# An audio tower's product-key experts: quads of a tile in two bursts over two PSUM banks, their diagonal blocks copied in 8 operations

## The chip, the cores and the metric

One Trainium2 chip, one of its cores. The metric is the device time of one execution in microseconds; lower is better.

## The reference

`x` is 32 clips of 40000 samples. Each clip is padded and cut into 313 frames of 128, and three stages follow, all in fp32:

```python
h = einsum('bfh,kh->bfk', frames, D)            # DCT, D is 128x128
y = layernorm(h); h = h + softmax(y @ y.T) @ y   # attention over the 313 frames of a clip
y = layernorm(h); h = h + product_key_ffn(y)
```

The last one is a layer of experts chosen by product keys. For each token and each of 8 heads, a query of 64 is normalised, scored against two sets of 64 keys, and the best 16 of each set are taken; the 256 sums of the pairs are ranked again, the best 16 stay, and their softmax gives weights. A chosen pair names one expert by the *sum* of its two places, so that only experts 0 to 126 occur. The output is the sum over heads and chosen experts of weight times gelu(hidden . down[e]) times up[e].

## The kernel before, in words

The kernel takes two clips at a time (16 pairs, `k`), 626 tokens, in five tiles of 128 tokens each (80 tiles; the last of a pair overlaps its neighbour). Work is written out in slots: a slot is a tile `t` (0 to 4) and a quarter `p` (0 to 3), and `drive` walks every engine through the slots in the same order. In slot (k, t, p) an engine first does `slot(k, t, p)`, the steps of the tiles in flight, then `front(k + 1, t, p)`, a share of the DCT, the attention and the projections of the next pair. In the text below t3 is "the slot" of t = 3, all four quarters. Every engine runs its own list in order; semaphores alone tie them.

A tile passes through the slots with a lag. Lag -1: its scores `SC` (TensorE, L483 and L484) and the copy `sraw` (ScalarE, L714). Lag 0: VectorE looks for the best 16 of each of 16 rows of 64 scores (L1023 to L1035). Lag 1: VectorE ranks the candidates (L1075 to L1084). Lag 2: GpSimd makes the weights and the experts' numbers, `Yw` and `Ye` (L886), and in quarter 3 TensorE transposes them into the PSUM tiles `EB` and `U` (`rows`, L490 and L494). Lag 3: ScalarE makes `hi` from `EB` (quarter 0, L674), VectorE `lo`, and the one-hot tiles `alpha` and `beta` (L1042 to L1054); TensorE and ScalarE take the weights apart into three bf16 parts `wp` by turns (L689, then L501, L717, L501, L720), and GpSimd multiplies them onto `beta`: `bw` (quarter 3, L894). Lag 4: the quads. Lag 5: GpSimd adds the blocks (`ws`, L851), multiplies by the gelu (`G`), ScalarE sets them in a block diagonal (`Gd`), TensorE multiplies by the experts' rows (`FO`, L522 and L523), ScalarE copies (`ofin`, L727), and SyncE stores.

The quads are what the change touches. A quad is four tokens; one matmul pair of 128x48 (L534) scatters the weights of four tokens over the experts, and of the 128 x 48 result only four diagonal blocks of 32 partitions are wanted. A tile has 32 quads. Before, each quarter does eight of them, 16 matmuls, into one bank of PSUM, `QB[p % 2]`, 384 of its 512 columns; ScalarE then copies the four diagonal blocks, 32 partitions x 96 columns each (L734), into `WD`. `FO` lies in the last 128 columns of the second bank.

```python
                    bank = QB[p % 2]
                    after(pe, s["wd_full"], 4 * (n - 4) + p - 1)
```

Steps of the next pair that the prediction names: `v3` on VectorE (L985) waits in t3 for the statistics `VAR` (TensorE, L449 and L450), which are issued behind quarter 2; `sq`, the squares (ScalarE, L656), in t2 and t3, for which the matmuls of L440 wait by turns; `hidT` and `stdT` (L661 to L666) in quarter 0 of t4, for which the scores wait; the transposes and the DCT of the pair after next behind quarter 3 of t4, with twelve ScalarE operations; the exponentials `E` (L631) behind quarter 3 of t0 and quarter 0 of t1; the squares of `h2c` (L596) behind quarter 0 of t2.

Of the kernel before, what the change touches and what calls it, by code (L numbers as in the profile page):

```python
# [12 lines left out]
ACT = mybir.ActivationFunctionType  # L13
# [8 lines left out]
NT = 5  # L22
# [45 lines left out]
def after(eng, sem, value):  # L68

    if isinstance(value, int) and value <= 0:  # L70
        return
    eng.wait_ge(sem, value)


def exists(k, t, lag):

    return not isinstance(k, int) or 0 <= NT * k + t - lag < NTILES


def build(nc, x, Wq, bq, ln_g, ln_b, keys0, keys1, down, up, ident_d, dct_d, indc_d, sel_d, row8_d, sel3_d, out):  # L80
# [4 lines left out]
    with ctx:  # L85
# [3 lines left out]
        def pb(name, shape):  # L89
            return ctx.enter_context(nc.psum_tensor(name, shape, F32))  # L90
# [137 lines left out]
        U = pb("U", [128, 512])  # L228
        EB = pb("EB", [128, 512])
        STE = EB[:, 0:256]  # L230
        QB = [pb(f"QB{i}", [128, 512]) for i in range(2)]
        FO = QB[1][:, 384:512]
        FB = [pb(f"FB{i}", [128, 512]) for i in range(2)]

# [137 lines left out]
        def _(pe):  # L372
# [130 lines left out]
            def slot(k, t, p):  # L503
                n = NT * k + t
                if p == 0 and t == NT - 1 and exists(k, 0, 0):
                    inner(k)
                if p == 1 and exists(k, t, -1):
                    k1, t1 = (k, t + 1) if t < NT - 1 else (k + 1, 0)
                    scores(k1, t1)
                if p == 1 and exists(k, t, 3):  # L510
                    pe.wait_ge(s["w1_full"], n - 2)
                    less(RING[(t - 3) % NT], 0).then_inc(s["rest1_full"], 1)
                if p == 2 and exists(k, t, 3):
                    pe.wait_ge(s["w2_full"], n - 2)
                    less(RING[(t - 3) % NT], 1).then_inc(s["rest2_full"], 1)
                if p == 3 and exists(k, t, 5):

                    after(pe, s["wd_full"], 4 * (n - 4) + 2 if exists(k, t, 4) else 4 * NTILES)
                    pe.wait_ge(s["gd_full"], n - 4)
                    pe.wait_ge(res_full[RING[t]], 16 * ring_use(k - 1, t) + 16)  # L520
                    for y in range(NY):
                        mm(FO, Gd[:, y, :], upR[:, y, :], start=(y == 0), stop=False)  # L522
                    mm(FO, ident[:], res[:, RING[t], :], start=False, stop=True).then_inc(s["fo_full"], 1)  # L523
                if exists(k, t, 4):
                    buf = RING[(t - 4) % NT]
                    if p == 0:
                        pe.wait_ge(s["alpha_full"], n - 3)
                        pe.wait_ge(s["bw_full"], n - 3)
                    bank = QB[p % 2]
                    after(pe, s["wd_full"], 4 * (n - 4) + p - 1)  # L530
                    bwv = bw[:, buf, :, :].rearrange("p s (a g q) -> p s a g q", a=2, g=NG)
                    for u in range(8):
                        for a in range(2):
                            last = mm(bank[:, 48 * u:48 * u + 48], alpha[:, buf, a, :, 8 * p + u],  # L534
                                      bwv[:, :, a, :, 8 * p + u], start=(a == 0), stop=(a == 1))
                    last.then_inc(s["quads_full"], 1)
                if p == 3 and exists(k, t, 2):
                    after(pe, s["lo_full"], n - 2)
                    pe.wait_ge(s["y_full"], n - 1)
                    rows(Ye, identb, STE, True).then_inc(s["eb_full"], 1)  # L540
                    after(pe, s["w3_full"], n - 2)
                    rows(Yw, ident, U[:, 0:256], False).then_inc(s["st_full"], 1)
# [33 lines left out]
        def _(act):  # L576
# [91 lines left out]
            def slot(k, t, p):  # L668
# [49 lines left out]
                if p == 2 and exists(k, t, 3):  # L718
                    act.wait_ge(s["rest2_full"], n - 2)
                    A(wp[:, RING[(t - 3) % NT], 2, :], U[:, 0:256], ACT.Copy).then_inc(s["w3_full"], 1)  # L720
                if exists(k, t, 4):
                    act.wait_ge(s["quads_full"], 4 * (n - 4) + p + 1)
                if p == 3 and exists(k, t, 5):
                    buf = RING[t]
                    act.wait_ge(s["fo_full"], n - 4)
                    act.wait_ge(out_stored[buf], 16 * ring_use(k - 1, t) + 16)
                    A(ofin[:, buf, :], FO, ACT.Copy).then_inc(s["fin_full"], 1)  # L727
                if exists(k, t, 4):
                    if p == 0:
                        after(act, s["ws_steps"], 2 * (n - 5))  # L730
                    blocks = QB[p % 2][:, 0:384].rearrange("p (u s g) -> p s u g", u=8, g=NG)
                    for g in range(NG):
                        r = slice(32 * g, 32 * g + 32)
                        last = A(WD[r, RING[(t - 4) % NT], :, 8 * p:8 * p + 8], blocks[r, :, :, g], ACT.Copy)  # L734
                    last.then_inc(s["wd_full"], 1)

            def late(t, p):
# [16 lines left out]
        def _(pool):  # L754
# [91 lines left out]
            def slot(k, t, p):  # L846
                n = NT * k + t
                if p == 0 and exists(k, t, 5):
                    pool.wait_ge(s["wd_full"], 4 * (n - 4))
                    wd = WD[:, RING[t], :, :]  # L850
                    tt(ws[:], wd[:, 0:NY, :], wd[:, NY:2 * NY, :], ALU.add).then_inc(s["ws_steps"], 1)  # L851
                    pool.wait_ge(s["ws_steps"], 2 * (n - 5) + 1)
                    tt(ws[:], ws[:], wd[:, 2 * NY:3 * NY, :], ALU.add).then_inc(s["ws_steps"], 1)
                    pool.wait_ge(s["ws_steps"], 2 * (n - 5) + 2)
                    pool.wait_ge(s["gl_full"], k)
                    tt(G[:], ws[:], GL[:, :, t, :], ALU.mult).then_inc(s["g_full"], 1)
# [31 lines left out]
                if p == 3 and exists(k, t, 3):  # L888
                    buf = RING[(t - 3) % NT]
                    pool.wait_ge(s["w3_full"], n - 2)  # L890
                    pool.wait_ge(s["beta_full"], n - 2)
                    after(pool, s["quads_full"], 4 * (n - 4))
                    for i in range(3):
                        last = tt(bw[:, buf, NY * i:NY * i + NY, :], beta[:, buf, :, :],  # L894
                                  wp[:, buf, i, :].unsqueeze(1).to_broadcast([128, NY, 256]), ALU.mult)
                    last.then_inc(s["bw_full"], 1)
# [6 lines left out]
        def _(dve):  # L903
# [103 lines left out]
            def slot(k, t, p):  # L1007
# [29 lines left out]
                if p == 1:  # L1037
                    digits, sums = exists(k, t, 3), exists(k, t, 2)
                    old = RING[(t - 3) % NT]
                    if digits:  # L1040
                        dve.wait_ge(s["his_full"], n - 2)
                        V.scalar_tensor_tensor(out=lo[:], in0=STE, scalar=BASE, in1=hi[:, 0, :], op0=ALU.add, op1=ALU.subtract  # L1042
                                               ).then_inc(s["lo_full"], 1)
                        after(dve, s["quads_full"], 4 * (n - 4))
                        h8 = hi[:].rearrange("p c (m q) -> p c m q", q=NQ)
                        a8 = alpha[:, old, :, :, :].rearrange("p a (g c x) q -> p c (a g) x q", g=NG, c=NS)
                        for xx in range(NX // NS):
                            last = V.tensor_scalar(a8[:, :, :, xx, :], h8, BASE + float(NY * xx), None, ALU.is_equal)  # L1048
                        last.then_inc(s["alpha_full"], 1)
# [127 lines left out]
```

## Time and profile before

| | us |
|---|---|
| median of 3 runs (lowest, highest) | 2089.96 (2086.35, 2092.89) |
| the profiled execution, its own time | 2086.75 |
| its span | 2084.9 |
| busy VectorE / TensorE / GpSimd / ScalarE | 1924.9 / 1702.7 / 1561.5 / 1214.0 |
| mean granted clock of TensorE | 0.772 |

VectorE begins its first tile at 92.3 us and its last at 2001.1 us, 79 tiles later; what lies before are the weights and the first pair's stages, what lies behind the last tiles' later lags. DMA moves 25 MB in all and is of no account. PE is TensorE, DVE VectorE, ACT ScalarE, POOL GpSimd; L534 is line 534 of the kernel above. A row of the timeline has the start in us from the span's start, the duration, the engine, the line, and in brackets how long the engine sat idle before it and what ended that.

### The profile page before, as it was taken

The page shows a single profiled execution, that of the slowest core. Times are in us where ns is not written, and L with a number is a line of the kernel's source. Part 1 is how long each engine was busy: PE and PEld are TensorE (multiplying, and loading weights), DVE is VectorE, ACT ScalarE, POOL GpSimd, SP SyncE. Part 2 cuts the span into 40 slices and gives each one's busy share as a digit, 9 for nine tenths or more (in the row PEclk, how much of TensorE's full clock was granted, in tenths as well). Part 3 has the DMA queues.
Part 4 walks back from the last instruction along what each step waited for, and adds up shares of the span by engine and source line. Part 5 has one row for each costly group of instructions (what it writes and reads, how often), then busy time and mean ns, then how long its engine had stood idle before and what let it go on. Part 6 is the DMA issues. An engine that isn't in the chain of part 4 may idle for free.

```text
span 2084.9 us, 49107 instructions
## 1 busy us (share of the span) xinstructions
PE 1702.7 (82%) x11935; PEld 1301.7 (62%) x11935; DVE 1924.9 (92%) x15878; ACT 1214.0 (58%) x3835; POOL 1561.5 (75%) x2561
## 2 busy tenths in 40 slices
PE   5567888878888888888888888888888888798766
PEld 3335576756767676675667667576665767567556
DVE  3299999999999999999999999999999999999992
ACT  3345656666565656656566665666665566665454
POOL 2238787886868788686878868778777878878765
PEclk9676878778777877887788678778867887787666
DMA  1000000000000000000000000000000000000000
GB/s 35 13 9 2 19 7 8 19 7 19 7 19 7 7 19 9 19 7 18 7 6 19 9 17 8 13 13 6 19 7 18 9 13 13 6 13 9 7 6 11
DMA packets 46676, 24.93 MB, mean 12 GB/s; under 512 B 4955, under 2 KB 46116, under 8 KB 46390
## 3 DMA queue, kind: packets, MB, share of 16 engines
q1 hardware_dynamic: 46390, 21.80, 3.8%
q8 instruction: 96, 1.57, 0.3%
q14 instruction: 190, 1.56, 0.2%
HBM read 11.52 MB, written 10.26 MB: 10 GB/s over the span
## 4 chain that ended last, share of the span: by engine, by line
PE 43%; DVE 23%; ACT 18%; POOL 10%; issue 5%; SPq 0%; another core or an unknown queue 0%; DMA 0%; POOLq 0%; DVEq 0%; ACTq 0%
PE QB L534 9%; PE FB L449 5%; PE SC L483 5%; ACT WD L734 4%; PE FB L440 4%; PE QB L522 4%; DVE alpha L1048 4%; DVE idx L1032 3%; DVE idx L1035 3%; DVE hrest L1026 3%; PE FB L429 3%; ACT hi L674 3%; PE FB L421 2%; POOL sa L764 2%; PE FB L397 2%
## 5 line engine op out<-in xcount | busy, mean ns | idle before, releaser
L894 POOL TENSOR_TENSOR bw<-beta,wp 128x1024 bf16<-128x1024 bf16 x240 | 508.0, 2147 | 121.3 <-ACT wp L720 121.3
L534 PE MATMUL QB<-bw,alpha 128*128 128x48 bf16 x5120 | 554.1, 277 | 32.2 <-issue 32.2
L534 PEld LDWEIGHTS QB<-bw,alpha 128*128 128x128 bf16 x5120 | 522.1, 151 | 69.9 <-issue 60.9
L734 ACT ACTIVATE WD<-QB 32x96 f32<-32x96 f32 x1280 | 307.0, 240 | 77.6 <-PE QB L534 66.1
L1048 DVE TENSOR_SCALAR alpha<-hi 128x1024 bf16<-128x1024 bf16 x640 | 276.0, 503 | 0.0
L483 PE MATMUL SC<-WK,hidT 128*128 128x512 f32 x320 | 228.8, 805 | 50.2 <-ACT stdT L666 36.3
L1032 DVE FIND_INDEX8 idx<-vals,sraw 128x8 uint32<-128x64 f32 x1280 | 250.9, 219 | 0.0
L1035 DVE FIND_INDEX8 idx<-vals,hrest 128x8 uint32<-128x64 f32 x1280 | 250.5, 219 | 0.0
L1026 DVE MATCH_REPLACE8 hrest<-vals,sraw 128x64 f32<-128x64 f32 x1280 | 249.6, 207 | 0.0
L842 POOL TENSOR_TENSOR ci<-idxf 128x64 f32<-128x64 f32 (+3 forms) x400 | 124.0, 345 | 121.2 <-DVE beta L1054 121.1
L727 ACT ACTIVATE ofin<-QB 128x128 f32<-128x128 f32 x80 | 22.2, 277 | 282.3 <-PE QB L534 279.6
L842 POOL TENSOR_TENSOR cs<-vs 128x64 f32<-128x64 f32 (+3 forms) x400 | 172.5, 467 | 6.3
L886 POOL TENSOR_TENSOR Ye<-ci,m 128x432 bf16<-128x432 f32 x80 | 174.8, 2186 | 0.0
L1023 DVE MAX8 vals<-sraw 128x8 f32<-128x64 f32 x1280 | 169.1, 208 | 0.0
L1030 DVE MAX8 vals<-hrest 128x8 f32<-128x64 f32 x1280 | 167.2, 207 | 0.0
L483 PEld LDWEIGHTS SC<-WK,hidT 128*128 128x128 f32 x320 | 72.9, 247 | 110.9 <-issue 54.4
L714 ACT ACTIVATE sraw<-SC 128x1024 f32<-128x1024 f32 x80 | 83.0, 1037 | 99.8 <-PE SC L484 99.0
L440 PE MATMUL FB<-hidTn,WcT 128*128 128x313 f32 x256 | 112.1, 589 | 34.2 <-ACT sq L656 23.4
L522 PE MATMUL QB<-upR,Gd 128*128 128x128 f32 x640 | 134.6, 378 | 4.5 <-issue 4.2
L674 ACT ACTIVATE hi<-EB,cdig 128x256 bf16<-128x256 f32 x320 | 124.9, 475 | 22.8 <-PE EB L494 21.7
L501 PE MATMUL U<-wp,minusb 128*128 128x256 bf16 x160 | 51.0, 319 | 103.1 <-ACT wp L717 71.7
L522 PEld LDWEIGHTS QB<-upR,Gd 128*128 128x128 f32 x640 | 123.6, 284 | 9.1 <-issue 7.7
(206 smaller groups left out, 3999.2 us busy)
## 6 DMA issues: line engine op xcount, KB each, us to landing
res<-h_scratch SPq DMA_DIRECT2D x80, 64.0 KB, 1.8
xin<-in_x SPq DMA_DIRECT2D x32, 128.0 KB
h_scratch<-h2n SPq DMA_DIRECT2D x32, 128.0 KB
out<-ofin SPq DMA_DIRECT2D x64, 64.0 KB, 1.5
h_scratch<-h2n SPq DMA_DIRECT2D x32, 28.5 KB
out<-ofin SPq DMA_DIRECT2D x16, 57.0 KB
xin<-in_x SPq DMA_DIRECT2D x32, 28.0 KB
xin<-in_x SPq DMA_DIRECT2D x32, 0.2 KB
```

The source lines that it names most:

```text
L440: mm(bank[:, 0:NF], WcT[:, 128 * c:128 * c + 128], hidTn[:, NF * b:NF * b + NF], start=True, stop=True).then_inc(f_full[c % 2], 1)
L483: mm(SC[:, cols], hidT[:, START[t1]:START[t1] + 128], WK[:, cols], start=True, stop=False)
L522: mm(FO, Gd[:, y, :], upR[:, y, :], start=(y == 0), stop=False)
L534: last = mm(bank[:, 48 * u:48 * u + 48], alpha[:, buf, a, :, 8 * p + u], bwv[:, :, a, :, 8 * p + u], start=(a == 0), stop=(a == 1))
L674: last = A(hi[:, c, :], STE, ACT.Identity, bias=cdig[:, c:c + 1])
L734: last = A(WD[r, RING[(t - 4) % NT], :, 8 * p:8 * p + 8], blocks[r, :, :, g], ACT.Copy)
L842: last = tt(o, a0, a1, ALU.add)
L894: last = tt(bw[:, buf, NY * i:NY * i + NY, :], beta[:, buf, :, :], wp[:, buf, i, :].unsqueeze(1).to_broadcast([128, NY, 256]), ALU.mult)
L1026: V.match_replace(rest[i], vals[:, buf, i, 0:8], raw[i], -1e30).then_inc(chain, 1)
L1032: V.max_index(idx[:, buf, i, 0:8], vals[:, buf, i, 0:8], raw[i]).then_inc(chain, 1)
L1035: last = V.max_index(idx[:, buf, i, 8:16], vals[:, buf, i, 8:16], rest[i])
L1048: last = V.tensor_scalar(a8[:, :, :, xx, :], h8, BASE + float(NY * xx), None, ALU.is_equal)
```

## The change

The two banks become one tile `QBB` of 1024 columns. The quads of a tile come in two bursts, in quarters 0 and 2, of 16 quads each: eight in the first bank, eight in the second. ScalarE copies after each burst four blocks of 32 x 192 columns, over both banks. `wd_full` and `quads_full` count two per tile in place of four. `FO` (quarter 3) still lies in the second bank; it waits for the second copy of its slot, and the first burst of a slot waits for the `ofin` of the slot before. ScalarE no longer waits for quads in front of `ofin`.

```diff
-        QB = [pb(f"QB{i}", [128, 512]) for i in range(2)]
+        QBB = pb("QBB", [128, 1024])
+        QB = [QBB[:, 512 * i:512 * i + 512] for i in range(2)]
...
                 if p == 3 and exists(k, t, 5):
-                    after(pe, s["wd_full"], 4 * (n - 4) + 2 if exists(k, t, 4) else 4 * NTILES)
+                    after(pe, s["wd_full"], 2 * (n - 4) + 2 if exists(k, t, 4) else 2 * NTILES)
...
-                if exists(k, t, 4):
+                if p in (0, 2) and exists(k, t, 4):
                     buf = RING[(t - 4) % NT]
                     if p == 0:
                         pe.wait_ge(s["alpha_full"], n - 3)
                         pe.wait_ge(s["bw_full"], n - 3)
-                    bank = QB[p % 2]
-                    after(pe, s["wd_full"], 4 * (n - 4) + p - 1)
+                        after(pe, s["fin_full"], n - 5)
+                    after(pe, s["wd_full"], 2 * (n - 4) + p // 2)
...
-                    for u in range(8):
+                    for u in range(16):
+                        at = 512 * (u // 8) + 48 * (u % 8)
                         for a in range(2):
-                            last = mm(bank[:, 48 * u:48 * u + 48], alpha[:, buf, a, :, 8 * p + u],
+                            last = mm(QBB[:, at:at + 48], alpha[:, buf, a, :, 8 * p + u],
                                       bwv[:, :, a, :, 8 * p + u], start=(a == 0), stop=(a == 1))
...
-                if exists(k, t, 4):
-                    act.wait_ge(s["quads_full"], 4 * (n - 4) + p + 1)
+                if p in (0, 2) and exists(k, t, 4):
+                    act.wait_ge(s["quads_full"], 2 * (n - 4) + p // 2 + 1)
...
-                    blocks = QB[p % 2][:, 0:384].rearrange("p (u s g) -> p s u g", u=8, g=NG)
+                    blocks = QBB[:].rearrange("p (b c) -> p b c", b=2)[:, :, 0:384].rearrange(
+                        "p b (u s g) -> p s b u g", u=8, g=NG)
                     for g in range(NG):
                         r = slice(32 * g, 32 * g + 32)
-                        last = A(WD[r, RING[(t - 4) % NT], :, 8 * p:8 * p + 8], blocks[r, :, :, g], ACT.Copy)
+                        last = A(WD[r, RING[(t - 4) % NT], :, 8 * p:8 * p + 16].rearrange("p s (b u) -> p s b u", b=2),
+                                 blocks[r, :, :, :, g], ACT.Copy)
                     last.then_inc(s["wd_full"], 1)
```

GpSimd's and VectorE's waits on the two semaphores have their constants halved. The lines of the changed kernel stand one to three further down (the quads at L536, the copies at L737).

How the order moves, at the three places of which the prediction speaks. First TensorE in slot t3, from the first correction of `wp` (writes `U`) to the statistics of the next pair (`FB<-indc,sq`). Before:

```order
L501 MATMUL U<-wp,minusb 128x256 [waits w1_full]
L534 MATMUL QB<-bw,alpha 128x48 [waits wd_full]
L534 MATMUL QB<-bw,alpha 128x48 x15
L501 MATMUL U<-wp,minusb 128x256 [waits w2_full]
L534 MATMUL QB<-bw,alpha 128x48 [waits wd_full]
L534 MATMUL QB<-bw,alpha 128x48 x15
L449 MATMUL FB<-indc,sq 128x24 [waits wb_steps,sq_full]
```

And with the change:

```order
L502 MATMUL U<-wp,minusb 128x256 [waits w1_full]
L502 MATMUL U<-wp,minusb 128x256 [waits w2_full]
L536 MATMUL QBB<-bw,alpha 128x48 [waits wd_full]
L536 MATMUL QBB<-bw,alpha 128x48 x31
L450 MATMUL FB<-indc,sq 128x24 [waits wb_steps,sq_full]
```

Two bursts of 16 stood ahead of the statistics behind the first correction, each behind one correction; now one of 32 stands there, and another, in quarter 0, has taken the place of 16.

Second TensorE in slot t4, from the second correction of `wp` to `EB`, past `FO` (`QB<-upR,Gd`). Before:

```order
L501 MATMUL U<-wp,minusb 128x256 [waits w2_full]
L534 MATMUL QB<-bw,alpha 128x48 [waits wd_full]
L534 MATMUL QB<-bw,alpha 128x48 x15
L522 MATMUL QB<-upR,Gd 128x128 [waits res_full2,gd_full,wd_full]
L522 MATMUL QB<-upR,Gd 128x128 x3
L523 MATMUL QB<-res,ident 128x128
L534 MATMUL QB<-bw,alpha 128x48 [waits wd_full]
L534 MATMUL QB<-bw,alpha 128x48 x15
L490 MATMUL EB<-identb,Ye 128x128 [waits y_full,lo_full]
```

And with the change:

```order
L502 MATMUL U<-wp,minusb 128x256 [waits w2_full]
L536 MATMUL QBB<-bw,alpha 128x48 [waits wd_full]
L536 MATMUL QBB<-bw,alpha 128x48 x31
L523 MATMUL QBB<-upR,Gd 128x128 [waits res_full2,gd_full,wd_full]
L523 MATMUL QBB<-upR,Gd 128x128 x3
L524 MATMUL QBB<-res,ident 128x128
L491 MATMUL EB<-identb,Ye 128x128 [waits y_full,lo_full]
```

The burst that stood between `FO` and `EB` has gone ahead of `FO`, and `wd_full`, for which `FO` waits, now counts the copy of the burst right ahead of it.

Third ScalarE in the same slot, from the copy of the second part `wp` to the first transposed tile of the pair after next. Before:

```order
L717 ACTIVATE wp<-U 128x256 [waits rest1_full]
L734 ACTIVATE WD<-QB 32x12x8 [waits quads_full]
L734 ACTIVATE WD<-QB 32x12x8 x3
L720 ACTIVATE wp<-U 128x256 [waits rest2_full]
L734 ACTIVATE WD<-QB 32x12x8 [waits quads_full]
L734 ACTIVATE WD<-QB 32x12x8 x3
L709 ACTIVATE GL<-E 128x640 [waits g_full,gelu_full]
L727 ACTIVATE ofin<-QB 128x128 [waits out_stored2,fo_full,quads_full]
L734 ACTIVATE WD<-QB 32x12x8 x4
L604 ACTIVATE xT<-FB 128x313 [waits f0_full]
L604 ACTIVATE xT<-FB 128x313 [waits f1_full]
```

And with the change:

```order
L719 ACTIVATE wp<-U 128x256 [waits rest1_full]
L722 ACTIVATE wp<-U 128x256 [waits rest2_full]
L737 ACTIVATE WD<-QBB 32x12x16 [waits quads_full]
L737 ACTIVATE WD<-QBB 32x12x16 x3
L711 ACTIVATE GL<-E 128x640 [waits g_full,gelu_full]
L729 ACTIVATE ofin<-QBB 128x128 [waits out_stored2,fo_full]
L606 ACTIVATE xT<-FB 128x313 [waits f0_full]
L606 ACTIVATE xT<-FB 128x313 [waits f1_full]
```

The copy between the two parts of `wp` and the one behind `ofin` are gone; the one that is left there has twice the columns.

## Rows read from the trace of the kernel before

**Rows 1.** Part 1 of the page: busy us, share of the span, instructions.

```profile
PE 1702.7 (82%) x11935; PEld 1301.7 (62%) x11935; DVE 1924.9 (92%) x15878; ACT 1214.0 (58%) x3835; POOL 1561.5 (75%) x2561
```

**Rows 2.** Stretches: us; busy PE, PEld, DVE, ACT, POOL; PEclk; DMA share; GB/s.

```profile
1001.50:1018.60 17.10, 15.59 (x129) 12.83 (x129) 17.07 (x135) 12.11 (x37) 13.78 (x19) 1.00 0.03 10
1018.60:1028.80 10.20, 10.20 (x56) 10.15 (x56) 9.18 (x89) 0.00 (x0) 6.40 (x11) 0.50 0.00 0
...
300.00:1900.00 1600.00, 1365.27 (x9661) 1047.73 (x9662) 1557.07 (x12881) 981.65 (x3114) 1265.74 (x2064) 0.78 0.04 12
```

**Rows 3.** Waits of VectorE, 140 to 1950 us: total, times, longest.

```profile
DVE lo L1042 <- ACT hi L674: 23.0, 25, 2.1
DVE v L985 <- PE FB L450: 16.7, 14, 1.8
```

**Rows 4.** Waits of TensorE, 300 to 1900 us: the one for GpSimd.

```profile
PE EB L490 <- POOL Ye L886: 24.8, 13, 3.6
```

**Rows 5.** Timeline of TensorE, slot t3: start, duration, instructions, [idle before].

```profile
1005.50 1.77 PE L534 MATMUL QB<-bw,alpha 128*128 128x48 bf16 x16
...
1009.86 1.32 PE L440 MATMUL FB<-hidTn,WcT 128*128 128x313 f32 x4 [1.51 <-ACT sq L656]
...
1014.97 1.74 PE L534 MATMUL QB<-bw,alpha 128*128 128x48 bf16 x16
1016.53 1.01 PE L449 MATMUL FB<-indc,sq 128*128 128x24 f32 x8
...
1018.88 1.88 PE L449 MATMUL FB<-indc,sq 128*128 128x24 f32 x8
...
1025.28 2.05 PE L522 MATMUL QB<-upR,Gd 128*128 128x128 f32 x8
```

**Rows 6.** Groups by line, ScalarE: busy us, mean ns of one, idle before.

```profile
L734 ACT ACTIVATE WD<-QB 32x96 f32<-32x96 f32 x1280 | 307.0, 240 | 77.6 <-PE QB L534 66.1
...
L720 ACT ACTIVATE wp<-U 128x256 bf16<-128x256 f32 x80 | 30.6, 383 | 74.1 <-PE U L501 72.5
...
L727 ACT ACTIVATE ofin<-QB 128x128 f32<-128x128 f32 x80 | 22.2, 277 | 282.3 <-PE QB L534 279.6 <-PE QB L523 2.6
```

**Rows 7.** Timeline of ScalarE, slots t3 and t4.

```profile
1008.28 0.98 ACT L734 ACTIVATE WD<-QB 32x96 f32<-32x96 f32 x4
1009.29 0.93 ACT L656 ACTIVATE sq<-FB,bqc 128x313 f32<-128x313 f32 x2
...
1035.92 0.99 ACT L734 ACTIVATE WD<-QB 32x96 f32<-32x96 f32 x4
1036.93 0.73 ACT L661 ACTIVATE hidT<-hidTn 128x626 f32<-128x626 f32 x1
```

**Rows 8.** Timeline of VectorE, end of slot t3 and slot t4.

```profile
1025.48 0.20 DVE L985 TENSOR_SCALAR v<-FB 128x40 f32<-128x40 f32 x1 [1.02 <-PE FB L450]
...
1032.11 0.42 DVE L1042 SCALAR_TENSOR_TENSOR lo<-EB,hi 128x256 bf16<-128x256 f32 x1 [0.76 <-ACT hi L674]
```

**Rows 9.** Timeline of TensorE, slot t4.

```profile
1032.47 1.78 PE L534 MATMUL QB<-bw,alpha 128*128 128x48 bf16 x16
...
1046.06 2.02 PE L522 MATMUL QB<-upR,Gd 128*128 128x128 f32 x8
```

**Rows 10.** Timeline of TensorE, slots t0, t1 and t2.

```profile
1066.65 2.02 PE L522 MATMUL QB<-upR,Gd 128*128 128x128 f32 x8
...
1071.81 0.27 PE L490 MATMUL EB<-identb,Ye 128*128 128x128 bf16 x2 [1.19 <-POOL Ye L886]
...
1097.27 1.10 PE L522 MATMUL QB<-upR,Gd 128*128 128x128 f32 x8
...
1099.97 0.29 PE L490 MATMUL EB<-identb,Ye 128*128 128x128 bf16 x2
...
1102.83 1.73 PE L534 MATMUL QB<-bw,alpha 128*128 128x48 bf16 x16 [0.86 <-issue]
...
1124.02 0.29 PE L490 MATMUL EB<-identb,Ye 128*128 128x128 bf16 x2
```

More of the change, by code:

```diff
@@ L727, in slot @@
                     A(ofin[:, buf, :], FO, ACT.Copy).then_inc(s["fin_full"], 1)
-                if exists(k, t, 4):
+                if p in (0, 2) and exists(k, t, 4):
                     if p == 0:
                         after(act, s["ws_steps"], 2 * (n - 5))
-                    blocks = QB[p % 2][:, 0:384].rearrange("p (u s g) -> p s u g", u=8, g=NG)
+                    blocks = QBB[:].rearrange("p (b c) -> p b c", b=2)[:, :, 0:384].rearrange(
+                        "p b (u s g) -> p s b u g", u=8, g=NG)
                     for g in range(NG):
                         r = slice(32 * g, 32 * g + 32)
-                        last = A(WD[r, RING[(t - 4) % NT], :, 8 * p:8 * p + 8], blocks[r, :, :, g], ACT.Copy)
+                        last = A(WD[r, RING[(t - 4) % NT], :, 8 * p:8 * p + 16].rearrange("p s (b u) -> p s b u", b=2),
+                                 blocks[r, :, :, :, g], ACT.Copy)
                     last.then_inc(s["wd_full"], 1)
@@ L848, in slot @@
                 if p == 0 and exists(k, t, 5):
-                    pool.wait_ge(s["wd_full"], 4 * (n - 4))
+                    pool.wait_ge(s["wd_full"], 2 * (n - 4))
                     wd = WD[:, RING[t], :, :]
@@ L891, in slot @@
                     pool.wait_ge(s["beta_full"], n - 2)
-                    after(pool, s["quads_full"], 4 * (n - 4))
+                    after(pool, s["quads_full"], 2 * (n - 4))
                     for i in range(3):
@@ L1043, in slot @@
                                                ).then_inc(s["lo_full"], 1)
-                        after(dve, s["quads_full"], 4 * (n - 4))
+                        after(dve, s["quads_full"], 2 * (n - 4))
                         h8 = hi[:].rearrange("p c (m q) -> p c m q", q=NQ)
```

## The prediction

> **What bounds the kernel now.** I read the busy shares first: VectorE works 92% of the span, TensorE 82%, GpSimd 75%, ScalarE 58% [rows 1]. Halving ScalarE's copies of diagonal blocks therefore takes work from the engine with the most room. Then the stretches: between 300 and 1900 us VectorE is busy 1557 of 1600 us [rows 2], so one more microsecond is worth something only where VectorE waits. Its waits between 140 and 1950 us are two [rows 3]: 23.0 us in front of `lo`, for ScalarE's `hi`, and 16.7 us in front of `v3`, for TensorE's statistics (L449, L450), 14 times 1.2 us. So VectorE is the bound, but one with less than 3 us of waits per pair of clips (five tiles). The question is what stands right behind it. TensorE's own waits tell: the only slack that it takes from VectorE and GpSimd between 300 and 1900 us is 24.8 us for `Ye`, 13 times 1.9 us, once per pair [rows 4], and, in some pairs, a short one for `bw`. All its other waits are for ScalarE, which mostly waits for TensorE. The loop TensorE, ScalarE, TensorE thus has some 2 us per pair to spare, and the change must be read on that loop.
>
> **The counts.** TensorE's matmuls stay the same (16 per burst four times, or 32 twice). A burst of 16 takes 1.56 us to the next instruction and 1.74 us to its last result (the rows at 1014.97 and 1016.53, and the duration of the first) [rows 5]; 32 take 3.1 and 3.3 us. ScalarE: 1280 copies of 32x96 at 240 ns become 640 of 32x192. No row has that size; 128x128 out of the same banks takes 277 ns and 128x256 383 ns [rows 6]. The value between them at 192 columns is 330 ns, which I take; the ends are 277 and 383. Four in a row cost 0.98 us now [rows 7] and 1.34 us then, so ScalarE has 2 x 1.34 in place of 4 x 1.0 us per tile, 1.3 us less. That saving itself is worth nothing: ScalarE idles 42% of the span, and its freed time is spent waiting for TensorE. By the Trainium skill (ScalarE: Activation LUTs, What ACT_TABLE_LOAD costs) a copy takes 186 ns + 0.833 ns per column, less 93 ns of overlap behind another, an estimate of 0.79 us for four of today's and 1.10 us for four of the new. The trace has 0.98 for today's, so the rule is low here; by it three of the waits below would each be 0.24 us shorter, and the sum 10 us lower.
>
> **What moves.** I follow one pair of clips. "t3" is the slot whose VectorE mark is at 1001.5 us, then t4, t0, t1, t2. I count how much later TensorE starts `EB` (L490), the last matmuls of each slot, than it does now.
>
> t3. The double burst starts at 1005.50 and is complete 3.3 us later, at 1008.8; ScalarE, which copies the first blocks now at 1008.28, starts at 1008.85 and needs 0.35 us more, so the squares (L656) move from 1009.29 to 1010.2 [rows 7], 0.9 us. TensorE's L440 waits for them already [rows 5], and everything behind it moves by 0.8 to 0.9. Then the fourth burst now stands ahead of the statistics: +1.56. L449 starts 2.4 us later than 1016.53, and it runs without a pause to 1025.28. **VectorE's wait for `v3`, now 1.02 us [rows 8], becomes 3.2 to 3.4 us.** After `FO` the burst no longer follows, so `EB` moves by 0.8 only.
>
> t4. The double burst starts at 1032.47 + 0.8 [rows 9] and is complete at 1036.6, where ScalarE begins its copy at 1035.92 now; the copy comes 0.7 us later, takes 0.35 us longer, and `hidT`, `stdT`, the scores, `sraw` and the second correction `wp` queue behind it [rows 7]: +1.05 in place of +0.8. Now the third and fourth quarter run, and then `FO` (L522) waits for the copy of them, since it lies in the second bank: 0.2 us until the result is there plus 1.34. **Now it starts right behind the burst, at 1046.06 [rows 9]; then TensorE stands still for 1.6 us.** `EB` is 2.6 us late. Everything in front of the next `hi` (two transposes, the DCT, ScalarE's twelve operations on it) is as late, and so is `hi`. What is gained by there being no copy between `EB` and `hi` (a block of 0.98 us) shows only where nothing else stands between: VectorE's wait of 0.76 us at t4 [rows 8] goes, as VectorE comes 2.2 us late there itself.
>
> t0. The second burst's 1.56 us used to fill a wait for `wp`, so moving it costs nothing; the stop at `FO` costs 1.6 us again, plus 0.3 for the longer copy. Against this stands the wait for `Ye`, 1.19 us in this pair [rows 10], which is used up. `EB` is 3.1 us late.
>
> t1. Again +0.35 for the copy in front of the exponentials, again the burst's time goes into a wait, again 1.6 us in front of `FO` (now at 1097.27 right behind the burst, `EB` at 1099.97 [rows 10]). `EB` is 3.6 us late.
>
> t2. The wait of 0.86 us for `bw` at 1102.83 [rows 10] is used up; the double burst holds ScalarE's squares and all behind them up by 1.8 us; here L440 lies between the burst and `FO`, so `FO` doesn't wait, and the last burst is gone from behind it (-1.56). `EB` starts 2.7 us later than 1124.02.
>
> **The sum.** The loop from `EB` to `EB` costs 4.8 us more per pair (0.8, 1.8, 1.7, 1.3 with the used-up 0.86, and -0.8), of which 2.05 us go into the two waits of this pair. With the mean wait for `Ye`, 1.9 us, and 0.3 for `bw` (few pairs wait there), 2.2 us, some 2.6 us per pair are left, and VectorE, which needs `v3` and `hi` from this loop, follows it: its waits grow from 2.8 to some 5.4 us per pair. The stages of the next clips run beside the quads in 14 of the 16 pairs (in the first there are hardly any quads, in the last no stages of a next pair, and TensorE has room): 14 x 2.5 = 35 us, against the profiled execution's 2086.75. **I forecast 2122 us.** The median of the runs shown, 2089.96, lies 3 us above that execution; the forecast holds for either within its range. VectorE's, GpSimd's and the queues' work is unchanged; the loads and stores wait for `fin_full`, which moves with `FO` and is needed four slots on. The new wait of the first burst for the earlier `ofin` costs nothing: ScalarE copies it in 0.28 us while TensorE does `EB` and `U`, 1.9 us. What the copies cost decides most: with 277 ns each block is 0.2 us shorter, with 383 ns 0.2 us longer, at about eight places of a pair where TensorE waits for them: 1.7 us x 14 = 24 us either way.
>
> **Rivals.**
>
> *The loop has more slack than I count* (chance 0.14). Then only `v3` is felt: +2.2 us per pair, less what `hi` gives back by coming before its time, 1.6 us per pair at most (23.0 us of `lo` waits [rows 3] over 14 pairs). That is +0.6 us x 14: 2095 us. For it: many waits of TensorE for ScalarE show that the loop isn't tight in every place. Against: none of those lies between the burst and `FO`.
>
> *The clock gives it back* (0.12), the one that ends on the other side. TensorE's granted clock is 1.0 from 1001.5 to 1018.6 us and 0.5 (1.2 GHz) to 1028.8 [rows 2], just where the statistics and `FO` run; a group of eight takes 1.01 us at the one and 1.88 at the other [rows 5]. The half clock came after a stretch in which TensorE was busy 15.6 of 17.1 us. If three stops of 1.6 us per pair keep the full clock for most of the 10 us from 1018.9 to 1028.8, up to 5 us per pair come back. It decides from 2.5 us per pair on; then TensorE comes earlier than now, and of VectorE's 2.8 us of waits per pair half may go: 2086.75 - 14 x 1.4 = 2067 us. By the Trainium skill (TensorE: Matmul & The Clock Gate, Part 1) it is activity that releases the throttle, so that stops would rather cost; this trace shows the half clock behind the busiest stretch, and so leaves both open.
>
> *Wider copies are dearer* (0.12): at 383 ns or more, through the longer stride over two banks, 2146 us, by the bound above.
>
> The forecast itself has 0.62, with its own range from 2106 to 2138. The count of operations is as the change says it, so that it does nothing is no case.
>
> **Chances.** A measurement of this kernel tells about 0.3% from no change, 6 us. Faster: 0.12 (the clock). Within 0.3%: 0.08 (half of the first rival, and little of the forecast). Slower: 0.80. The range that leaves out the clock's case and the tail of the dear copies is 2094 to 2148.
>
> **What the profile will show.** If right: copies near 330 ns, 640 of them; TensorE idle about 1.6 us in front of the `FO` matmuls, for ScalarE's `WD`, in three slots of five; VectorE's wait for `v3` near 3.3 us per pair and the sum of its waits near 5.4; TensorE's wait for `Ye` gone. The forecast is wrong if TensorE's wait for `Ye` stays (the loop has slack), if the granted clock rises from its 0.78, or if `v3` waits no longer than now.

## The result and the profile after

The changed kernel takes 2188.2 us (median of 4 runs, 2186.7 to 2194.2), the kernel before 2088.5 in the runs beside them: 1.048 of its time, 95% interval 1.045 to 1.051. I had forecast 2122 us and a range from 2094 to 2148. It is slower, as forecast, but by 100 us in place of 35. The profiled execution took 2188.86 us, its span 2187.1.

Part 1 of the page of the changed kernel, which answers to [rows 1], and the group of the copies, which answers to [rows 6]:

```profile
PE 1818.1 (83%) x11935; PEld 1371.2 (63%) x11935; DVE 1874.7 (86%) x15878; ACT 1131.6 (52%) x3195; POOL 1552.7 (71%) x2561
...
L737 ACT ACTIVATE WD<-QBB 32x192 f32<-32x192 f32 x640 | 205.5, 321 | 283.6 <-PE QBB L536 278.1
```

ScalarE has the promised saving: 1214.0 us of work have become 1131.6, the copies 307.0 us have become 205.5, 321 ns each. It is worth nothing. Two other numbers matter. TensorE does the same 11935 matmuls and is busy 115 us longer, more than the whole loss; it is slower work, not more. And VectorE, the bound, has 50 us *less* to do (its eight `alpha` operations, 503 ns each before, take 426 on average, since they now meet other work of GpSimd) and still ends 102 us later. Its waits, against [rows 3], in the changed kernel from 150 to 2050 us (in total, times, longest):

```profile
DVE v L989 <- PE FB L451: 81.3, 14, 5.8
DVE lo L1046 <- ACT hi L676: 51.8, 27, 3.4
DVE n L1001 <- POOL n L836: 39.7, 15, 2.7
DVE sv L964 <- ACT hid L598: 13.9, 14, 1.0
```

That is the account of the loss on VectorE, the engine with the most work: `v3` +65 us, `lo` +29, two that were nearly absent, `n` +37 and `sv` +14, together +145, less 50 us of work. The stretch from 300 to 1900 us, against [rows 2], and in it the clock, of which 0.78 have become 0.73 (us; busy PE, PEld, DVE, ACT, POOL; clock; DMA share; GB/s), with the two stretches that turn out to decide:

```profile
1064.70:1075.30 10.60, 10.60 (x52) 10.60 (x51) 5.07 (x52) 1.29 (x4) 3.88 (x2) 0.50 0.00 0
1102.00:1110.00 8.00, 7.95 (x59) 5.80 (x57) 6.20 (x60) 3.53 (x20) 7.22 (x18) 0.81 0.06 15
300.00:1900.00 1600.00, 1384.87 (x9201) 1049.12 (x9197) 1431.07 (x12183) 868.40 (x2459) 1197.52 (x1973) 0.73 0.04 11
```

The same two stretches of the kernel before:

```profile
1016.50:1025.30 8.80, 8.80 (x54) 8.80 (x52) 7.96 (x82) 0.96 (x4) 6.48 (x4) 0.62 0.00 1
1049.90:1056.50 6.60, 6.55 (x60) 4.92 (x58) 6.60 (x65) 4.37 (x24) 6.29 (x13) 1.00 0.07 19
```

The first is the statistics in t3, 8.8 us before and 10.6 us after: the same matmuls (52 recorded, 54 before), wholly at the half clock. The second reaches from `EB` at the end of t4 to `hi` at the start of t0, 6.6 us before and 8.0 after; the clock was full and is so no more. TensorE's timeline in the changed kernel, t3 and then t4, against [rows 5, 9]:

```profile
1061.47 0.28 PE L502 MATMUL U<-wp,minusb 128*128 128x256 bf16 x1 [1.28 <-ACT wp L719]
1061.59 3.27 PE L536 MATMUL QBB<-bw,alpha 128*128 128x48 bf16 x32
1064.69 1.84 PE L450 MATMUL FB<-indc,sq 128*128 128x24 f32 x8
1066.79 1.88 PE L450 MATMUL FB<-indc,sq 128*128 128x24 f32 x8
...
1075.32 2.05 PE L523 MATMUL QBB<-upR,Gd 128*128 128x128 f32 x8
```

```profile
1095.00 3.30 PE L536 MATMUL QBB<-bw,alpha 128*128 128x48 bf16 x32
1099.72 2.08 PE L523 MATMUL QBB<-upR,Gd 128*128 128x128 f32 x8 [1.41 <-ACT WD L737]
1102.01 0.42 PE L491 MATMUL EB<-identb,Ye 128*128 128x128 bf16 x2
```

The burst of 32 now stands ahead of the statistics, whose first group of eight takes 1.84 us where it took 1.01. In t4 TensorE stops for 1.41 us in front of `FO`. VectorE's timeline shows both, against [rows 8]:

```profile
1075.52 0.20 DVE L989 TENSOR_SCALAR v<-FB 128x40 f32<-128x40 f32 x1 [5.75 <-PE FB L451]
...
1081.63 2.77 DVE L1052 TENSOR_SCALAR alpha<-hi 128x1024 bf16<-128x1024 bf16 x8
...
1087.59 0.48 DVE L1001 SCALAR_TENSOR_TENSOR n<-nw,n 128x80 f32<-128x80 f32 x1 [2.64 <-POOL n L836]
...
1111.58 0.42 DVE L1046 SCALAR_TENSOR_TENSOR lo<-EB,hi 128x256 bf16<-128x256 f32 x1 [3.37 <-ACT hi L676]
```

The wait for `v3` is 5.8 us, not 3.3, and that for `lo` at t0 3.4 us. The wait for `n` is new, and GpSimd's groups say where it is from; here its second `stdin` operation, in the kernel before and then in the changed one (mean of 16):

```profile
L813 POOL TENSOR_TENSOR stdin<-sdr,one 128x120 bf16<-128x120 f32 x16 | 10.4, 650 | 1.3
```

```profile
L817 POOL TENSOR_TENSOR stdin<-sdr,one 128x120 bf16<-128x120 f32 x16 | 55.0, 3439 | 1.3
```

It starts at 1081.62, the first of the eight `alpha` at 1081.63, and it ends at 1085.26, after the last (1084.40): an operation of 0.45 to 0.65 us is held up by as much as the `alpha` last. Before, the two engines met at other operations, and VectorE paid: its `alpha` took 4.13 us in that slot. Now it is spared 1.36 us there and then waits 2.64 us for an `n` that comes 2.8 us late (3439 - 650 ns); a wait of 0.76 us for `lo` and a slow `beta` (1.54 us, now 0.63) have gone with it, so that t4 lasts as long as before, 26.8 us against 26.5.

### The profile page after: what moved, and what is told of

The parts are those of the page before. It is cut to its first block, busy times and chain, and to the rows that moved or that the text cites. A ratio compares the mean times of both kernels' runs of the same rounds, so it can differ in the third digit from the quotient of the medians.

```text
span 2187.1 us, 48545 instructions
## 1 busy us (share of the span) xinstructions
PE 1818.1 (83%) x11935; PEld 1371.2 (63%) x11935; DVE 1874.7 (86%) x15878; ACT 1131.6 (52%) x3195; POOL 1552.7 (71%) x2561
## 4 chain that ended last, share of the span: by engine, by line
PE 62%; ACT 21%; DVE 10%; issue 3%; POOL 3%; SPq 0%; DMA 0%; ACTq 0%; another core or an unknown queue 0%; DVEq 0%; POOLq 0%
PE QBB L536 17%; ACT WD L737 6%; PE QBB L523 6%; PE FB L450 6%; PE FB L441 5%; PE SC L484 5%; PE FB L430 4%; PE U L495 4%; PE U L491 3%; ACT sraw L716 3%; PE FB L422 2%; PE FB L398 2%; ACT hi L676 2%; ACT Gd L697 2%; DVE idx L1036 1%
## 5 line engine op out<-in xcount | busy, mean ns | idle before, releaser
L536 PE MATMUL QBB<-bw,alpha 128*128 128x48 bf16 x5120 | 529.4, 278 | 15.9 <-issue 13.9
L536 PEld LDWEIGHTS QBB<-bw,alpha 128*128 128x128 bf16 x5120 | 506.9, 150 | 35.5 <-issue 31.8
L737 ACT ACTIVATE WD<-QBB 32x192 f32<-32x192 f32 x640 | 205.5, 321 | 283.6 <-PE QBB L536 278.1
L1052 DVE TENSOR_SCALAR alpha<-hi 128x1024 bf16<-128x1024 bf16 x640 | 225.0, 426 | 0.0
L523 PE MATMUL QBB<-upR,Gd 128*128 128x128 f32 x640 | 147.9, 405 | 73.7 <-ACT WD L737 72.0
L523 PEld LDWEIGHTS QBB<-upR,Gd 128*128 128x128 f32 x640 | 129.3, 297 | 86.5 <-ACT WD L737 82.5
L890 POOL TENSOR_TENSOR Ye<-ci,m 128x432 bf16<-128x432 f32 x80 | 173.6, 2170 | 0.0
L729 ACT ACTIVATE ofin<-QBB 128x128 f32<-128x128 f32 x80 | 22.2, 278 | 264.2 <-PE QBB L524 264.2
L846 POOL TENSOR_TENSOR cs<-vs 128x64 f32<-128x64 f32 (+3 forms) x400 | 149.1, 412 | 6.3
L450 PE MATMUL FB<-indc,sq 128*128 128x24 f32 x640 | 145.6, 379 | 0.7 <-ACT sq L658 0.7
L450 PEld LDWEIGHTS FB<-indc,sq 128*128 128x128 f32 x640 | 141.3, 323 | 1.1 <-ACT sq L658 1.1
```

The source lines that it names most:

```text
L450: mm(bank[:, 40 * tt:40 * tt + 24], sq[:, c, cols], indc[:, c, :], start=(c == 0), stop=(c == 3))
L536: last = mm(QBB[:, at:at + 48], alpha[:, buf, a, :, 8 * p + u], bwv[:, :, a, :, 8 * p + u], start=(a == 0), stop=(a == 1))
L737: last = A(WD[r, RING[(t - 4) % NT], :, 8 * p:8 * p + 16].rearrange("p s (b u) -> p s b u", b=2), blocks[r, :, :, :, g], ACT.Copy)
L846: last = tt(o, a0, a1, ALU.add)
L890: last = tt(Y[:].rearrange("p c h -> p h c"), src, m[:], ALU.mult)
```

## The experiments

Three theories. **A, the place of the work**: the statistics stand behind one more burst, and `FO` stops for the copy; the clock only varies. **B, the clock**: TensorE idles no longer than before (215 of 1600 us from 300 to 1900 us, 235 before), its matmuls are slower. **C**: the wide copies or the bursts of 32 as such. Each experiment was timed beside the kernel before, whose medians in them were 2087.0 to 2088.2 us.

| experiment | us | ratio to before (95%) | granted clock |
|---|---|---|---|
| the change | 2188.2 | 1.048 (1.045 to 1.051) | 0.720 |
| e1, `FO` in a bank of its own | 2151.5 | 1.029 (1.025 to 1.032) | 0.704 |
| e2, before, with the stops | 2134.5 | 1.021 (1.018 to 1.024) | 0.725 |
| e3, bursts in quarters 1 and 3 | 2210.8 | 1.062 (1.058 to 1.065) | 0.736 |
| e4, order of the change, narrow copies | 2189.4 | 1.049 (1.046 to 1.051) | 0.717 |
| e5, stops filled | 2166.4 | 1.037 (1.035 to 1.039) | 0.745 |
| e6, more waits filled | 2166.8 | 1.038 (1.036 to 1.040) | 0.769 |
| e7, before, waits filled | 2089.3 | 1.001 (0.999 to 1.002) | 0.784 |
| e9, statistics first | 2144.3 | 1.027 (1.025 to 1.029) | 0.743 |
| e10, statistics first and own bank | 2091.1 | 1.001 (1.000 to 1.002) | 0.729 |
| e11, before, statistics first | 2069.2 | 0.991 (0.989 to 0.993) | 0.756 |
| e12, before, statistics late | 2110.5 | 1.011 (1.008 to 1.013) | 0.769 |

The clock and the waits shown are those of one profiled execution each; those of e1 (2163.6 us), e2 (2138.7) and e3 (2179.3) lie some way from the median of their kernel.

**e4: the width of the copies.** Against the kernel before, the bursts of 16 of quarters 0 and 1 both run in quarter 0, those of 2 and 3 in quarter 2, each into its own bank and copied by four operations of 96 columns.

```diff
-                if exists(k, t, 4):
+                for q in (p, p + 1) if p in (0, 2) and exists(k, t, 4) else ():
```

> The order of the change (bursts of 16 one behind the other in quarters 0 and 2, FO behind the last copy), but the copies as before: each burst of 16 in its own bank is copied by four operations of 32x96 as soon as it is done. Theory A and B (the order): nearly the changed kernel's time, 2150 to 2190 us, the stop in front of FO 1.1 us in place of 1.4. Rival C (the wide copies): near the kernel before, under 2120 us.

2189.4 us: the change's time. The wide copies are not at fault: with narrow ones in the same order the loss is the same. The 32 matmuls in a row are in this kernel too, so it says nothing of them.

**e2: the stops alone.**

```diff
-                    after(pe, s["wd_full"], 4 * (n - 4) + 2 if exists(k, t, 4) else 4 * NTILES)
+                    after(pe, s["wd_full"], 4 * (n - 4) + 3 if exists(k, t, 4) else 4 * NTILES)
```

> The kernel before, with the one wait of FO raised by one, so that FO waits for the copy of the third quarter's quads, as in the change it waits for the second copy. Stops of 0.2 + 1.0 us in t4, t0 and t1. Theory A: 3.6 us per pair less the 2.2 us of slack, 1.4 us x 14 = +20, about 2108 us. Theory B: if pauses between matmuls bring the half clock, the granted clock falls below 0.76 and the time goes beyond 2130 us; if the clock stays at 0.77, pauses alone are not its cause.

Waits of TensorE from 300 to 1900 us (total, times, longest), and the stretch:

```profile
PE QB L522 <- ACT WD L734: 42.5, 39, 1.1
...
300.00:1900.00 1600.00, 1398.08 (x9341) 1059.83 (x9339) 1514.07 (x12510) 954.24 (x3034) 1206.88 (x1999) 0.73 0.04 12
```

Three stops of 1.1 us per pair, 3.3 us x 14 = 46 us, and the time rose by 46 us. I had let 2.2 us per pair of them disappear in slack. TensorE's wait for `Ye` did disappear, but TensorE was busy 1398 of 1600 us with fewer instructions of its own (9341 against 9661), at a granted clock of 0.73 in place of 0.78: what the waits gave up, slower matmuls took. That the two cancel, so that the loss equals the stops, is chance.

**e1: the change without the stops.** `FO` moves to the free half of the bank of `U`, and waits for the last `wp`.

```diff
-        FO = QB[1][:, 384:512]
+        FO = U[:, 256:384]
...
-                    after(pe, s["wd_full"], 2 * (n - 4) + 2 if exists(k, t, 4) else 2 * NTILES)
+                    after(pe, s["w3_full"], n - 2 if exists(k, t, 3) else NTILES)
+                    after(pe, s["fin_full"], n - 5)
```

> The changed kernel, with FO moved out of the quads' banks into the free half of the bank of U, so that it no longer waits for the second copy; it waits for the third part of wp instead, done long before. Theory A (the stops): the three stops of 1.41 us per pair in front of FO (55.0 us between 300 and 1900 us) are gone, 4.2 us x 14 pairs, so 2188 - 59 = about 2130 us. Theory B (the clock): TensorE's idle time per pair is the same before and after the change (18.0 and 17.4 us), and only its matmuls take longer, at a granted clock of 0.73 in place of 0.78; the stops' time then turns up as idle time elsewhere, and unless the clock rises the time stays above 2160 us.

2151.5 us (2143 to 2164), between the two: -37. Its waits of VectorE from 150 to 2000 us:

```profile
DVE v L990 <- PE FB L451: 85.9, 14, 6.5
DVE n L1002 <- POOL n L837: 39.5, 15, 2.7
DVE lo L1047 <- ACT hi L677: 23.7, 20, 3.3
```

The wait for `lo` has halved, to what it was before the change; those for the statistics and for `n` stay. So the loss has two parts, and the stops are one.

**e9: the statistics ahead of the second burst.** In t3, quarter 2, TensorE now issues the statistics of the next pair between the second correction of `wp` and the burst; nothing else of the change is touched.

```diff
+                if (t, p) == (3, 2) and 0 <= k < PAIRS - 1:
+                    statistics(k + 1)
                 if p in (0, 2) and exists(k, t, 4):
```

> The changed kernel, with the statistics of the next pair (t3) ahead of the second burst, where they stand behind it in the change. Theory A: VectorE's wait of 5.8 us for them falls by the burst's 3.1 us, the loop is as long as before since TensorE's work in front of EB is the same, and now FO stops in t3 too (1.4 us): within 20 us of 2188, 2170 to 2205. Theory B: the time follows TensorE's granted clock; if it stays at 0.72, so does the time. If the late statistics alone were the cause, it would fall by 3.1 x 14 = 43 us to 2145.

2144.3 us, -44. I had written 2145 for "the late statistics alone", 3.1 x 14 = 43, but that the number fits is luck: the waits below moved by other amounts. My own expectation under A, 2170 to 2205, was a miss. VectorE's waits from 150 to 2000 us:

```profile
DVE lo L1052 <- ACT hi L682: 113.1, 29, 5.0
DVE sv L970 <- ACT hid L604: 13.0, 14, 3.0
DVE v L995 <- PE FB L410: 4.7, 14, 0.9
```

The wait for `v3` is shorter by 77 us, and the one for `n`, which came with it, by 37 (2.6 us are left); 61 us of it have come back at `lo`: behind the burst `FO` now stops in t3 too, in four slots of five (52 stops in 13 pairs).

**e10: both.** The edits of e1 and e9 together.

> The changed kernel with both: the statistics of the next pair ahead of the second burst (alone -44 us) and FO in the free half of U's bank (alone -37 us). If the two causes are independent and between them make up the change's loss: 2188 - 44 - 37 = 2107 us, VectorE's wait for lo at t0 (8.2 us per pair in e9) below 4 us. If there is a third cause of the same size in the wide copies, it stays above 2125 us. If the granted clock follows the stops alone, it is back at 0.77.

2091.1 us, within 0.3% of the kernel before, with the 8 wide copies and bursts of 32 of the change. The two edits give back 44 and 37 us alone and 97 together, nearly the whole 100: each hides part of the other. But this is more than a repair: in the kernel before the statistics stood behind three bursts of 16, here they stand behind one of 32, and that place is worth 18 us to the kernel before as well (e11, 2069.2 us). Against e11 22 us of the change's loss are left, and no run says whether they belong to the bursts of 32 or to something else. The mean clock doesn't rank the kernels: it is 0.729 here, hardly above the change's 0.720. What remains of VectorE's waits, 150 to 2000 us (in e11 the one for `lo` is 18.0 us; against the kernel before, part of the longer waits is made up for by 24 us less of VectorE's own work):

```profile
DVE lo L1053 <- ACT hi L683: 62.8, 28, 3.3
DVE v L996 <- PE FB L410: 3.4, 14, 0.7
```

**e12: a dose of lateness in the kernel before.** Ahead of its statistics 16 matmuls run whose result nobody reads (`fill` issues `mm(dst, bKs[:, 0:128], bKs[:, 0:256])`).

```diff
+                if p == 2 and t == 3 and exists(k, t, 4):
+                    after(pe, s["wd_full"], 4 * (n - 4) + 2)
+                    fill(QB[1][:, 0:256], 16)
```

> The kernel before with 16 matmuls without use (128x256, 1.7 us at the full clock) ahead of the statistics of t3: the statistics late by about one burst, and nothing else of the change. If late statistics alone hold VectorE: +1.7 us per pair, at most 0.8 of it given back at lo in t4: 14 x 0.9 to 1.7 = +13 to +24 us, 2101 to 2112. If the half clock then lies over the whole of the statistics, as in the change (10.4 us long in place of 8.8): up to 22 us more, 2120 to 2135 us.

2110.5 us, the upper end of the first range. `DVE v` waits 35.9 us in place of 16.7, +1.4 us per pair, and the time rises by 1.7 us per pair, about what the 16 matmuls take. The pairs, though, are of two kinds. The statistics in two neighbouring pairs (us; busy PE, PEld, DVE, ACT, POOL; clock; DMA share; GB/s), and `v3` in three:

```profile
1023.14:1033.83 10.69, 10.69 (x52) 10.69 (x52) 6.18 (x64) 0.00 (x0) 4.64 (x3) 0.50 0.01 2
1151.10:1158.36 7.26, 7.26 (x53) 7.26 (x52) 6.13 (x64) 0.00 (x0) 4.65 (x3) 0.76 0.00 0
```

```profile
1033.87 0.20 DVE L993 TENSOR_SCALAR v<-FB 128x40 f32<-128x40 f32 x1 [4.55 <-PE FB L450]
1158.40 0.20 DVE L993 TENSOR_SCALAR v<-FB 128x40 f32<-128x40 f32 x1 [1.17 <-PE FB L450]
1282.98 0.20 DVE L993 TENSOR_SCALAR v<-FB 128x40 f32<-128x40 f32 x1 [4.53 <-PE FB L450]
```

In 6 of the last 14 pairs the half clock lies over the whole of the statistics, as in the change; in the other 8 they take 7.3 us and VectorE waits no longer than before, late as they are. So the wait for `v3` is set by the clock over the statistics as much as by their start. And the pair takes as long either way: 124.5 us from the first of these `v3` to the second, 124.6 from there to the third; the pair that ends with the short wait has 2.6 us of waits for `lo`, the other 1.2, and the rest is VectorE's own work. The run therefore can't tell lateness from the 1.7 us of work that it adds to TensorE's loop.

**e5, e6, e7: the clock by itself.** In e5 the stops of the changed kernel are filled with ten such matmuls each; in e6 the waits in front of the second correction too; in e7 the longer waits of the kernel before.

```diff
+                if p == 3 and t in (4, 0, 1) and exists(k, t, 4):
+                    pe.wait_ge(s["w3_full"], n - 2 if exists(k, t, 3) else NTILES)
+                    fill(U[:, 256:512], 10)
```

> The changed kernel, with ten matmuls of 128x256 whose result nobody reads put in front of FO in t4, t0 and t1, where TensorE stands still for 1.41 us (30 matmuls more per pair; at the full clock some 1.1 us a place, at the half clock 2.1 us). Theory B, in the form that the stops bring the half clock: the granted clock rises from 0.72 and the time falls below 2188 us, down to 2150. Theory A (only idle time on the loop counts): no gain, and up to 0.7 us x 3 x 14 = 30 us more, 2190 to 2220 us.

> As e5_filled_stops, and matmuls without use also in front of the second correction of wp (6, 14, 20 and 6 in t4, t0, t2, t3), where TensorE waits 9.5 us per pair for ScalarE. Theory B: the granted clock rises above 0.77 and the time falls further, below 2150 us. Theory A: as slow as the changed kernel or slower by what the fillers overshoot, 2190 to 2230 us.

> The kernel before, with matmuls without use in its longer waits of TensorE (8 and 8 in t0 in front of the two corrections, 12 in t2, 12 in front of the scores of t4). Theory B: the half clock, 53 of 123 us per pair, shrinks, and what VectorE waits for comes earlier: its waits are 2.9 us per pair, so at most 14 x 2.9 = 41 us, 2050 to 2080 us. Theory A: nothing gained, 2088 to 2110 us.

e5: the stops' time is now work without use, and the kernel is 22 us faster, the clock 0.745. That is theory B's effect shown by itself: of the 37 us that taking the stops out gives (e1), filling them gives 22, without `FO` finding its bank free any sooner. So a stop costs more here than the time in which nothing is done. e6 brings the clock to 0.769, the level before the change, and gains nothing more; e7 gains nothing from 0.784. In e6 the statistics still lie at 0.50 in 12 of the last 14 pairs, and VectorE waits 80.1 us for them, as long as ever. A reading that fits all three is that the clock pays only where a matmul that VectorE waits for runs at it; no run changes it there alone, and fillers that run too long could hide a gain.

**e3: bursts in quarters 1 and 3.** The second burst stands behind `FO` again, the first behind the scores.

```diff
-                if p in (0, 2) and exists(k, t, 4):
+                if p in (1, 3) and exists(k, t, 4):
```

> Two bursts and 8 wide copies as in the change, but in quarters 1 and 3, the second behind FO: no burst is moved ahead of the statistics, and FO finds its bank free. Theory A (the place of the bursts costs, not the wide copies): VectorE's wait for the statistics goes below 1 us per pair, no stop in front of FO, 2075 to 2095 us. Rival C (the wide copies or the burst of 32 themselves cost, by holding up ScalarE's queue and the half clock): above 2110 us. Theory B alone doesn't say; if the clock is 0.77 here it is the order that sets it.

A miss on both sides: 2210.8 us (five runs, 2179 to 2225, the widest scatter here; even the fastest is 91 us above the kernel before). VectorE's waits from 150 to 2000 us in its profile of 2179 us:

```profile
DVE lo L1048 <- ACT hi L677: 103.1, 44, 6.4
DVE v L991 <- PE FB L451: 24.4, 14, 1.8
DVE rden L977 <- PE FB L430: 14.1, 4, 3.8
```

The statistics are nearly on time (1.7 us of wait per pair, where A said below 1), but `hi` isn't: the burst of 32 and its copy of 1.3 us now lie right in front of `EB` and `hi`. That this place is the cause is my reading of the order; no run tests it. A third wait, for `rden`, came in four places. Why the runs scatter is open.

**e11: what it was good for.** The kernel before, with the statistics one burst earlier (the edit of e9, ahead of the third burst of 16).

> The kernel before with the statistics ahead of the third burst of t3 alone. If VectorE's wait for them (1.2 us per pair) is worth its time: 2088 - 14 x 1.2 = 2071 us. If the burst that is now 9 us later makes the loop longer (FO stands right behind it and the copy), or the next wait takes its place: 2085 to 2100 us.

2069.2 us (2067.4 to 2071.6), 0.9% under the kernel before, the fastest of all. VectorE's waits from 150 to 2000 us, against [rows 3]:

```profile
DVE lo L1048 <- ACT hi L680: 18.0, 23, 3.3
DVE n L1003 <- POOL n L838: 2.6, 1, 2.6
```

The wait for `v3` has left the list, 16.7 us, nothing took its place, and the kernel is 18 us faster.

## Why the prediction was right and wrong

*What bounds*: right. VectorE has the most work in both, and the loop of TensorE and ScalarE behind it decides; the saving on ScalarE was worth nothing.

*The counts*: right. 640 copies at 321 ns (330 taken), four of them in 1.32 us (1.34), the stop 1.41 us in three slots of a pair (1.6). The estimate by the Trainium skill (ScalarE: Activation LUTs, What ACT_TABLE_LOAD costs) for four of them, 1.10 us, is low by 0.2. The third rival, dearer copies, is dead by the duration, and by e4 the copies matter little in any case. One row I misread: the wait for `bw` stands in every pair, 11.0 us in 13 pairs, 0.85 us each and not 0.3. Read rightly it would have brought the forecast lower still.

*t3*: half right. L449 was to start 2.4 us late; VectorE's wait was to be 3.2 to 3.4 us. The start is late as said: from VectorE's mark it is 17.3 us (1064.69 - 1047.44) against 15.0 (1016.53 - 1001.53), 2.3 us. But I took the 8.8 us that the statistics last [rows 5] as fixed. They last 10.6 us (52 instructions at a granted clock of 0.50 in place of 0.62), and VectorE is there somewhat earlier: 5.8 us of wait. That the half clock would follow a change of order, I had written only as a chance in the other direction. How much of the time this costs by itself isn't shown; in e12 3.4 us of such a wait came and went and the pair stayed as long.

*t4 and t0*: the same kind of miss, and a path that I hadn't followed. `hi` of t0 was to be late by what the stop costs; VectorE would then wait about 1.3 us there by my schedule, and it waits 3.4. The stop came as said, but the 6.6 us from `EB` to `hi` became 8.0, the clock 0.81 in place of 1.00. e5, which fills the stops, brings the `lo` waits from 51.8 down to 34.0 us. The path: what `v3` starts on GpSimd ends in `stdin`, and TensorE transposes it ahead of the scores. TensorE in t4, before and then changed:

```profile
1034.07 0.46 PE L457 MATMUL FB<-identb,stdin 128*81 128x128 bf16 x5
1038.54 2.05 PE L483 MATMUL SC<-WK,hidT 128*128 128x512 f32 x2 [4.01 <-ACT stdT L666]
```

```profile
1086.27 0.45 PE L458 MATMUL FB<-identb,stdin 128*81 128x128 bf16 x5 [0.44 <-POOL stdin L822]
1088.82 2.04 PE L484 MATMUL SC<-WK,hidT 128*128 128x512 f32 x2 [2.10 <-ACT stdT L668]
```

Counted from `EB` (1029.12 and 1077.59), the transposes come 8.7 us later in place of 5.0, and the scores 11.2 in place of 9.4. The `stdin` that the `alpha` held up thus delays TensorE by up to 1.8 us as well as VectorE.

*The sum*: **the step that failed is the price of the loop**, "4.8 us more per pair" less 2.2 us of slack, with every matmul at its old duration. From one `EB` to the next (us, mean of 13 pairs, by the slot that the second one ends):

| slot | before | changed | more | forecast |
|---|---|---|---|---|
| t3 | 25.8 | 28.9 | 3.0 | 0.8 |
| t4 | 20.6 | 24.4 | 3.8 | 1.8 |
| t0 | 22.8 | 23.9 | 1.1 | 0.5 |
| t1 | 29.6 | 28.8 | -0.8 | 0.5 |
| t2 | 24.1 | 23.8 | -0.2 | -0.9 |
| pair | 122.9 | 129.7 | 6.8 | 2.7 |

What is missing lies in t3 and t4. The slack was there, and used up: the two waits, 24.8 and 11.0 us in 13 pairs or 2.8 us per pair, are gone from TensorE's list. So the loop costs some 9.6 us per pair and not 4.8, and TensorE's matmuls take 115 us longer in all, 7.2 us per pair, at a granted clock of 0.73 in place of 0.78. e2 shows the same on a smaller scale: the waits shrink, the matmuls slow down, and 3.3 us of stops cost 3.3 us. VectorE's waits came to 13.3 us per pair, not 5.4, of which 3.6 us are made up for by its own shorter work.

*The rivals*: the loop with more slack falls by the same runs. The clock was the right thing to doubt and had the wrong sign. I read the half clock behind a busy stretch [rows 2] as a sign that work brings it. With stops added to the kernel before (e2) the granted clock of the stretch 300 to 1900 us falls from 0.78 to 0.73, with stops filled (e5) it rises from 0.73 to 0.75. By the Trainium skill (TensorE: Matmul & The Clock Gate, Part 1), activity releases the throttle; the averages of these runs agree, while the stretch of the statistics does not: TensorE is busy there for all of 10.6 us and is granted 0.50. Had I gone by the page, the stops would have counted for more than their length, and the forecast would have lain above 2122.

*Open*: what brings the half clock over the whole of the statistics. From the third pair on it lies there in every pair of the change, e1, e4 and e5 (0.50), in 12 of 14 pairs of e6, and in 6 of 14 of e12, where no double burst stands in front of them. It is 0.55 to 0.62 in the kernel before and 0.64 to 0.67 in e9 and e10. e1 shows that it is not the stops. I have no run that changes the clock there alone. Open too are the 22 us between e10 and e11.

## What to carry to other kernels

When an engine that isn't the bound gets its work in fewer and larger pieces, ask first what the larger piece is now in front of: here one burst moved ahead of the one result that the bound was already waiting for, and the accumulator of another product shared its bank. Look for the reverse as well, since the list of the bound's waits names it: the result waited for, moved ahead of work that nobody waits for, gave 0.9% for one moved block (e11). And before taking slack off for a stop of TensorE, ask what its matmuls cost at the half clock: filling the stops with work without use, which saves none of their length, gave 22 us (e5).

## What the runs showed of the hardware

The mean granted clock doesn't rank these kernels: at 0.729 (e10) the time is that of the kernel before at 0.772, and at 0.769 (e6) it is 2167 us.

The half clock can lie over a stretch in which TensorE never pauses, and in one pair of clips and not the next: the same statistics took 10.7 us at 0.50 and 7.3 us at 0.76 in neighbouring pairs of one execution (e12).

Four ScalarE copies of 32x192 out of PSUM one behind the other take 1.32 us at 321 ns each, so these do not overlap at all; nor do those of 96 columns, 0.98 us at 240 ns.

VectorE's `alpha` and GpSimd's small operations disturb each other, and which of the two pays changes with what meets what. In t4 of the kernel before, the eight `alpha` took 4.13 us and no GpSimd operation beside them was held up by a microsecond; in the changed kernel they took 2.77 us and the one `stdin` under them 3.64 us, where 0.45 had done. 50 us of VectorE's work were saved over the kernel in that way, and they went into waits.
